# Zeroing the exponentials' diagonal blocks on POOL in place of 256 mask products on TensorE

### What does this kernel compute?

```python
att = jnp.einsum('bhql,bhkl->bhqk', q_for_k, k_lat) * L ** (-0.5)
causal = jnp.tril(jnp.ones((T, T), dtype=bool))
att = jnp.where(causal[None, None], att, -jnp.inf)
att = jax.nn.softmax(att, axis=-1)
y_lat = jnp.einsum('bhqk,bhkl->bhql', att, v_lat)
```

### What was edited?

The score tiles get no mask on TensorE any more: their exponentials are taken of unmasked scores. GpSimd then overwrites the upper (later) half of each diagonal block of the exponentials with zero, one `affine_select` for each of the 160 tiles, over 128 or 2x128 columns. The product with the values waits for GpSimd's semaphore in place of ScalarE's. The masks of the max tiles stay.

```diff
+        def pool_score(pool, g, u):
+
+            k = g * ST_UNITS + u
+            pool.wait_ge(st_exp, k + 1)
+            cols = [col for _, _, col in ST_TILES[u]]
+            blocks = probs[:, k % P_SLOTS, :].rearrange("p (n w) -> p n w", w=P)
+            blocks = blocks[:, 0, :] if len(cols) == 1 else blocks[:, 0:cols[1] // P + 1:cols[1] // P, :]
+            nc.gpsimd.affine_select(out=blocks, in_=blocks, pattern=[[0, len(cols)], [1, P]][2 - len(cols):],
+                                    compare_op=ALU.is_ge, fill=0.0, base=0,
+                                    channel_multiplier=-1).then_inc(later_zeroed, 1)
...
             for h, j, col in ST_TILES[u]:
-                nc.tensor.matmul(bank[:, col:col + T - P * j], kstack[g % NSTACK][:, h, j * P:(j + 1) * P],
-                                 qstack[g % NSTACK][:, h, j * P:T], start=True, stop=False)
-                mm = nc.tensor.matmul(bank[:, col:col + P], ident_b, mask_kq, start=False, stop=True)
+                mm = nc.tensor.matmul(bank[:, col:col + T - P * j], kstack[g % NSTACK][:, h, j * P:(j + 1) * P],
+                                      qstack[g % NSTACK][:, h, j * P:T], start=True, stop=True)
             mm.then_inc(st_mm, 1)

         def pe_values(pe, g, j):

-            pe.wait_ge(st_exp, ST_UNITS * g + 1 + max(WHERE[(h, j)][0] for h in range(GH)))
+            pe.wait_ge(later_zeroed, ST_UNITS * g + 1 + max(WHERE[(h, j)][0] for h in range(GH)))
...
             "pool": dict(embed=pool_embed, stats=pool_stats, bias=pool_bias, rope_sum=pool_rope_sum,
-                         rope_parts=pool_rope_parts),
+                         rope_parts=pool_rope_parts, score=pool_score),
```

More of the change, by code:

```diff
@@ L261, in build_program @@
         earlier = parts["earlier"].rearrange("p (t i j) -> p t i j", t=NT, i=NGRP)
-        ident_b, mask_kq, mask_qk = (masks[:, k, :] for k in range(3))
+        ident_b, _, mask_qk = (masks[:, k, :] for k in range(3))
         ring = probs[:, :, :].rearrange("p s t -> p (s t)")
@@ L304, in build_program @@
         mx_mm, mx_red, maxT_ready = sem("mx_mm"), sem("mx_red"), sem("maxT_ready")
-        st_mm, st_exp = sem("st_mm"), sem("st_exp")
+        st_mm, st_exp, later_zeroed = sem("st_mm"), sem("st_exp"), sem("later_zeroed")
         val_ready, pv_mm = sem("val_ready"), sem("pv_mm")
```

### What does the profiler show before the change?

The page is one execution under the profiler, slowest core; times in us unless marked ns, Lnnn a source line. Parts: engine busy times, 40 slices in busy tenths (PEclk is TensorE's granted clock), DMA queues, the critical chain, the costliest instruction groups (busy, mean ns, idle before and its releaser), DMA issues.

```text
span 729.3 us, 10166 instructions
## 1 busy us (share of the span) xinstructions
PE 654.3 (90%) x3650; PEld 496.9 (68%) x3650; DVE 433.7 (59%) x824; ACT 265.4 (36%) x449; POOL 118.2 (16%) x113
## 2 busy tenths in 40 slices
PE   5678695988996889969899899999999999999996
PEld 4565463656764566746666588888888888888884
DVE  6757463575665946647367567784545455545453
ACT  1131252333443334514344744553233322332321
POOL 6635140260412503213000000000000000000000
PEclk8687898799998989979989999999999999999999
DMA  7196466165561663736643135431221121212221
GB/s 243 45 116 93 53 87 88 26 85 66 71 85 21 88 87 46 92 39 87 89 58 75 47 129 161 143 117 41 79 72 60 41 90 59 74 30 87 73 58 45
DMA packets 31378, 57.29 MB, mean 79 GB/s; under 512 B 4608, under 2 KB 7328, under 8 KB 31328
## 3 DMA queue, kind: packets, MB, share of 16 engines
q1 hardware_dynamic: 30560, 54.54, 39.4%
q0 software_dynamic: 768, 2.10, 0.9%
HBM read 29.10 MB, written 2.23 MB: 43 GB/s over the span
## 4 chain that ended last, share of the span: by engine, by line
PE 70%; DMA 13%; DVE 9%; SPq 3%; issue 2%; ACT 2%; POOL 1%; DVEq 0%; ACTq 0%
PE bank L1136 27%; PE bank L1154 13%; DMA qstack<-qlat_lo 11%; PE bank L616 5%; PE bank L637 5%; PE bank L654 5%; PE bank L586 4%; PE bank L673 3%; DVE rowmax L892 3%; PE bank L639 2%; DVE prod L873 2%; PE bank L618 2%; SPq L421 2%; DVE xn L854 1%; PE bank L598 1%
## 5 line engine op out<-in xcount | busy, mean ns | idle before, releaser
L1136 PE MATMUL bank<-xs_hi,wex 128*128 128x512 f32 x576 | 179.1, 392 | 0.0
L892 DVE TENSOR_REDUCE rowmax<-bank 128x1 f32<-128x512 f32 (+3 forms) x176 | 108.7, 637 | 60.3 <-PE bank L618 59.6
L753 ACT ACTIVATE probs<-bank 128x512 f32<-128x512 f32 x160 | 92.4, 597 | 101.8 <-PE bank L639 100.1
L1136 PEld LDWEIGHTS bank<-xs_hi,wex 128*128 128x128 f32 x576 | 107.0, 188 | 22.0 <-issue 0.4
L1136 PE MATMUL bank<-xs_lo,wex 128*128 128x512 f32 x288 | 112.3, 390 | 0.0
L616 PE MATMUL bank<-kstack,qstack 96*128 96x512 f32 (+3 forms) x256 | 94.1, 412 | 6.4 <-DVE rowmax L892 5.7
L637 PE MATMUL bank<-qstack,kstack 97*128 97x512 f32 (+3 forms) x256 | 91.5, 409 | 2.0 <-DMA qstack<-rowmaxT 1.5
L1154 PE MATMUL bank<-hidr_hi,wex 128*128 128x512 f32 x288 | 88.8, 389 | 1.0 <-DVE hidr_lo L1183 1.0
L1169 DVE TENSOR_TENSOR hid<-hid,spread 128x512 f32<-128x512 f32 x64 | 44.3, 692 | 65.2 <-ACT hid L1162 65.1
L1179 ACT CAST hidr_hi<-hid 128x512 fp32r<-128x512 f32 x72 | 44.7, 621 | 101.9 <-DVE hid L1173 101.9
L1162 ACT ACTIVATE hid<-bank 128x512 f32<-128x512 f32 x72 | 43.0, 598 | 88.0 <-PE bank L1136 88.0
(11 more groups left out here) (145 smaller groups left out, 882.4 us busy)
## 6 DMA issues: line engine op xcount, KB each, us to landing
spread<-comb_dram SPq DMA_DIRECT2D x64, 256.0 KB, 3.2
qstack<-qlat_hi SPq DMA_DIRECT2D x32, 256.0 KB, 7.6
kstack<-krope_hi SPq DMA_DIRECT2D x64, 128.0 KB, 5.2
wstage<-in_experts SPq DMA_DIRECT2D x18, 384.0 KB, 3.0
qstack<-qlat_lo SPq DMA_DIRECT2D x16, 256.0 KB, 9.9
kstack<-krope_lo SPq DMA_DIRECT2D x32, 128.0 KB, 4.8
out<-ytok SPq DMA_DIRECT2D x8, 256.0 KB, 2.1
probs<-in_raw_rest SPq DMA_DIRECT2D x1, 832.0 KB, 6.0
```

What stands on the lines that cost most here:

```text
L753: nc.scalar.activation(probs[:, k % P_SLOTS, :], st_banks[k % 3][:], ACT.Exp, scale=SCORE_SCALE).then_inc(st_exp, 1)
L892: nc.vector.tensor_reduce(rowmax[:, h0:h0 + heads, i], mx_banks[k % 2][:, 0:heads * width].rearrange("p (h w) -> p h w", h=heads), AX_X, A ...
L1136: mm = nc.tensor.matmul(bank[:], w, x, start=(j == 0), stop=(j == len(terms) - 1))
```

### How fast was the old version?

| | before |
|---|---|
| time, median of 3 runs | 731.67 us (727.75 to 740.97) |
| the profiled execution: own time, span | 731.14 us, 729.3 us |
| PE (TensorE matmul) busy | 654.3 us, 90% |
| DVE (VectorE) busy | 433.7 us, 59% |
| ACT (ScalarE) busy | 265.4 us, 36% |
| POOL (GpSimd) busy | 118.2 us, 16%, 113 instructions |
| score masks (L639), PE | 256 products, 59.8 us busy, 242 ns each |
| max masks (L618), PE | 256 products, 60.1 us busy, 242 ns each |
| stretch 100 to 400 us | attention in its steady state |
| stretch 450 us to the end | experts: PE busy 272.56 of 280 us |

### What happened to the run time?

The edit cost 1.4% of the run time.

| | before | changed |
|---|---|---|
| median time | 731.5 us (727.75 to 740.97, 4 runs) | 740.53 us (737.5 to 742.12, 4 runs) |
| ratio | | 1.014, 95% interval 1.0093 to 1.0186 |
| profiled execution, time and span | 731.14, 729.3 us | 739.76, 737.6 us |
| PE busy | 654.3 us | 642.9 us |
| POOL busy | 118.2 us | 173.3 us |

The change made the kernel slower by 1.4%. Ratios leave out executions that were some per cent longer at a lower clock, and differ from the quotients of two medians over all runs by up to 0.4%; where this matters, both are given.

A forecast was written before the change was run, and what follows sets the result against it. The prediction took the attention as bound by TensorE, alternating with VectorE's row maxima and a latent-query transfer. It summed 731.7 - 12 (masks) + 2 (select waits) = 721.7 us, rounded to 721 for low-clock savings, range 706 to 735.

The forecast's parts named there:

- A mask costs 0.09 us, 23 us in all: Attention score products on TensorE: each of 256 removed mask products was estimated to free 0.09 us of queue, 23 us together.
- Half of it, 12 us, reaches the end: Of the 23 us freed in TensorE's queue in the attention, about half, 12 us, should shorten the kernel.
- Two reasons: Attention: saved time becomes longer waiting for the latent queries' transfer, and elsewhere TensorE waits for VectorE's row maxima, 637 ns each.
- The selects take 0.3 to 0.65 us, some 75 us: GpSimd in the attention: 160 added selects over 128 to 256 columns, 0.3 to 0.65 us each, some 75 us in all.
- The wait costs 0.15 us a group, 2 to 3 us in all: Values products at a group's start need one select more: 0.15 us a group, 2 to 3 us in all.
- The strongest way to the other side: Selects well over 1 us, or GpSimd stuck at a rope sum: 16 groups lose 2-3 us each, about 750 us; slower chance 0.12.
- Unmasked products save more where the clock is low: Attention score products: without masks they may save a little more at low clock, taking the forecast from 721.7 to 721 us.

### Why was the prediction wrong?

The main cause of the measured outcome is a new wait at the end of each group of heads: the product with the values now waits for GpSimd's select, which stands in one queue with LayerNorm, rope, embedding and bias operations. The same selects made on other data, with the values products waiting for ScalarE as before, gave a ratio of 0.9993; with the wait it is 1.014, so the wait is 10.7 us (6.7 by the medians of all runs). Against this the removal of 256 mask products brought 3.4 us (ratio 0.9953). The selects' work without the wait cost about 2.9 us, which is near the noise. These three are steps from the kernel before to the changed one, so they add up to its 10.2 us (1.4% of 731.5) by construction. A separate run bears them out: adding the selects and the wait to a kernel that kept its masks cost 9.8 us.

- **A mask costs 0.09 us, 23 us in all: held.** Two unmasked products of 256 columns stand 0.16 us apart, masked ones 0.24, so 0.08 us each and 20 us in all.
- **Half of it, 12 us, reaches the end: failed in size.** Taken out alone, the masks were worth 3.4 us. Two reasons were given for the half that is lost. A longer wait for the latent queries' transfer didn't come: 32.7 us for 31.6. The wait for row maxima did rise, from 13.2 to 26.1 us. With the maxima halved in length the removal added 5.2 us of this wait in place of 12.9, but the times leave open how much was gained: 9.5 us for 2.5 by the medians, 5.9 for 3.4 by the ratios, with intervals that overlap. The rise isn't due to the maxima's length alone: 5.5 us of it are two waits behind VectorE's routing operations, some of which took 1.2 to 1.3 us in place of 0.23 beside GpSimd's rope operations. The prediction has no term for this.
- **The selects take 0.3 to 0.65 us, some 75 us: somewhat too long.** It is 292 ns for 128 columns and 418 ns for 256, 57.3 us in all. The added 128 columns cost 126 ns, 0.98 ns each. The Trainium skill (GPSIMD Engine Reference, section 3.1) has 1.03 cycles per element for its shortest loop bodies, from which an estimate at the 1.2 GHz of its section 1 is 0.86 ns; the trace agrees roughly and is a little slower.
- **The wait costs 0.15 us a group, 2 to 3 us in all: this is the step that failed.** It was taken for one select, mostly hidden behind other values products. It measures 10.7 us, 0.67 a group. The trace has TensorE idle for 15.7 us in 14 waits, where it was 0.2 us before. Twelve of them are of 0.26 to 0.98 us: the select's own 0.42 us and what GpSimd is doing when the exponentials come, in one case that was followed a LayerNorm operation of 1.04 us and an earlier select. One is 2.00 and one 5.86 us, the latter behind an embedding addition of 2.33 us and bias additions; in its place the kernel before waited 3.12 us for row maxima. With these additions moved to another place of the queue the wait was 6.1 us shorter in all. The time was 4 us less by the ratios (1.0084) and the same by the medians, so a gain isn't shown.
- **The strongest way to the other side** named this mechanism, GpSimd busy as exponentials queue, but blamed a rope sum that waits for VectorE, and gave 2 to 3 us a group and 750 us. In the two waits that were followed the operations in the way were LayerNorm, embedding and bias operations and earlier selects, and the cost was about a quarter of that size. Between 0.15 and 2 to 3 us a group the prediction weighed no middle case, and there the outcome fell, above its range.
- **Unmasked products save more where the clock is low: no such gain shows.** TensorE's mean granted clock over the run fell from 0.934 to 0.924 with the masks taken out and to 0.907 in the changed kernel, and it stayed at 0.934 where masks were kept and selects added. This view of the stretch from 90 to 430 us (busy us and count of each engine, then PEclk, DMA share, GB/s) is of the kernel with masks and selects:

```profile
90.00:430.00 340.00, 293.43 (x2049) 199.07 (x2049) 206.03 (x446) 139.00 (x244) 129.26 (x223) 0.92 0.49 66
```

and this of the changed kernel:

```profile
90.00:430.00 340.00, 280.88 (x1800) 190.18 (x1799) 208.79 (x446) 137.96 (x245) 128.70 (x223) 0.89 0.50 66
```

TensorE, busy for 281 in place of 293 us of this stretch, was at 1.2 in place of 2.4 GHz for 22% of it, where it is for 16% with masks and selects and in the kernel before (0.92 in both). Worked out from these two means, 340 x 0.03 = 10 us of full-speed time is an estimate of the most that the lower clock can have taken; a part of it fell in waits and cost nothing. Both kernels have the same time within their intervals (1.0134 and 1.014), so once the wait is there no gain of the removal can be told from the noise: what it saves goes into longer waits (for selects 15.7 against 9.9 us, for maxima 15.9 against 8.9) and perhaps the clock. Filling TensorE's idle stretches of the changed kernel with 155 products raised the clock from 0.907 to 0.922 and not the speed (1.0131). How much the clock takes stays open.

The Trainium skill (TensorE: Matmul & The Clock Gate, "HAM oscillation") tells of a kernel in which TensorE starts each burst of products throttled after a wait for a transfer. The traces agree in so far as the clock here is low where such waits are, 0.81 to 0.93 in each 50 us of the first 400 of the kernel before, and 1.00 in the experts.

### What carries over to other kernels?

Before work moves from a busy engine to an idle one, look at the moment when its result is needed and at what that engine's queue holds then, not at its busy share: 57 us of selects on an engine that was busy for 16% cost 10.7 us by the wait alone. A wait in a trace isn't a cost yet: the longest one here, 5.86 us, stands where 3.12 us were waited before. Price the removed work by what is waited for next: where a second engine keeps pace with the first (here 13 us of waits for row maxima became 26), 20 us of freed time can be worth 3. Freed time also moves the work of other engines against each other, here VectorE's routing into GpSimd's rope operations. Where an operation must change engines, place it so that its consumer has other work for longer than one operation of the new engine's queue.

### What did the runs show of the hardware?

VectorE's LayerNorm operation on 256 columns takes 0.41 us in the median of the kernel before and up to 2.44. In the changed kernel it is 0.49 and up to 1.36. The slow ones run beside GpSimd's two-input operations, in the kernel before as in the changed one. Timeline of the kernel before:

```profile
154.28 3.73 DVE L854 TENSOR_SCALAR xn<-h_all,meanvar,rstd 128x256 f32<-128x256 f32 x2
...
155.46 2.40 POOL L447 TENSOR_TENSOR h_all<-h_all,pos_enc 128x1024 f32<-128x1024 f32 x1
```

Two of them take 3.73 us together and end 0.15 us after GpSimd's addition. Four in a row take 1.37 us alone, 1.64 beside selects and 3.16 beside two of GpSimd's rope operations. VectorE's routing operations on 64 columns, which read two inputs from SBUF, went from 0.23 us to 1.17 to 1.28 beside GpSimd's rope operations. The row maxima, which read PSUM, kept their 636 ns with 57 us more of GpSimd's work. The Trainium skill (GPSIMD Engine Reference, section 1) says that GpSimd's SBUF interfaces are shared with VectorE and that contention arises with VectorE instructions in a 2-port mode or with two SBUF inputs; the trace agrees for the routing operations, with two SBUF inputs, and for the PSUM readers, which weren't slowed. Whether the LayerNorm operation runs in a 2-port mode no run here shows.
